# A two-layer macaron block on eight cores: first projections of the linear attention among the down products, turns and sums in other places, and outputs ahead of states

### Which function is being tuned?

```python
# layer 0
x = x + 0.5 * ffn0(layernorm(x))          # hidden size 3072, int weights / 127
x = x + linear_attention(layernorm(x))    # 16 heads of 64, causal
x = x + 0.5 * ffn0(layernorm(x))
# layer 1
x = x + 0.5 * ffn1(layernorm(x))
x = x + softmax_attention(layernorm(x))   # one head of 1024, not causal
x = x + 0.5 * ffn1(layernorm(x))

def ffn(x):
    return (silu(x @ wg.T) * (x @ wu.T)) @ wd.T

def linear_attention(x):                  # for each head, step by step in t
    q, k, v = softplus(x @ Wq.T) + EPS, softplus(x @ Wk.T) + EPS, x @ Wv.T
    kv = kv + outer(k_t, v_t); z = z + k_t
    out_t = (q_t @ kv) / (q_t @ z + EPS)
    return out @ Wo.T
```

### What was edited?

The first projections of the linear attention (tile 0: two halves each of k, q and v) are issued behind the down products 6, 7, 9, 10, 14 and 15 of the last group of f = 0, into the banks 6 and 7, with their softplus on ScalarE and VectorE beside it; the buffers of q, k, v move, as two sets that are LSET apart, so that the first set lies where the last group's hidden values are read first (slabs are renumbered). In the DMA queue the turns of k and q of tile 0 stand among those of XT. In the group-0 part of f = 0, 2 and 3 six down products instead of eight stand ahead of the quads, and the first quad waits for its differences behind its first products. The statistics, layer norms, turns, sums and differences of group 0 are handed out in other places (for f = 0 the turns of tiles 8 to 11 one unit earlier, each normalization one turn earlier). In the linear attention a group's outputs are issued ahead of its states; the outputs keep the signal p_os and no longer wait for the addition before, the states wait for it and have a signal p_st. For f = 3 the loads of chunks 1, 2 and 3 wait, besides, for the turns of probabilities 13, 14 and 15 of 16. Uses of the helpers dve_mn, dve_fin, act_ex, act_ln and act_vev replace the same code inside the attention; they are left out of this cut, but for their new waits.

```diff
--- before.py
+++ after.py
@@ -37,7 +37,7 @@
       ((6144, 7168, 8192), (9216, 10240, 11264)),
       ((43008, 44032, 47104), (48128, 22528, 23552)))
 WD = (0, 36864, 36864, 36864)
-SLAB = (((6144, 8192), (10240, 12288), (14336, 16384)),
+SLAB = (((8192, 6144), (10240, 14336), (12288, 16384)),
         ((43008, 45056), (47104, 0), (2048, 4096)),
         ((43008, 45056), (47104, 0), (2048, 4096)),
...
@@ -46,7 +46,8 @@
 
 
 WK, WQ, WV, WO = 24576, 32768, 40960, 0
-QT, KT, QTK, KTK, V65 = 8192, 10240, 12288, 14336, 16384
+QT, KT, QTK, KTK, V65 = 8192, 9216, 10240, 11264, 12288
+LSET = 6176
 AM, OTK, OT, SBD = 18464, 20000, 21024, 51200
 
...
@@ -71,7 +72,10 @@
 
 GROUPS = ((0, 1, 2), (3, 4, 5), (6, 7))
 KQ = {"k0": 0, "k1": 1, "q0": 2, "q1": 3}
-STEPS = [(s, 0) for s in ("k0", "k1", "q0", "q1", "v0", "v1")]
+
+STEP0 = ("k0", "k1", "q0", "q1", "v0", "v1")
+BEHIND0 = {6: "k0", 7: "k1", 9: "q0", 10: "q1", 14: "v0", 15: "v1"}
+STEPS = []
 for _t in range(15):
...
@@ -191,17 +195,19 @@
         else:
             e.wait_ge(XD[n % 4], 16 * (n // 4 - 3))
 
+
+    EARLY = (6, 0, 6, 6)
+
     def ffn_order(f):
 
 
         for j in range(12):
             yield (0, j // 2, j % 2) if f == 1 else (0, j % 6, j // 6)
-        if f != 1:
-            for i in range(8):
-                yield 0, i
+        for i in range(EARLY[f]):
+            yield 0, i
         for p in range(3):
             yield 0, p, 1, "q"
-        for i in range(0 if f == 1 else 8, NTL):
+        for i in range(EARLY[f], NTL):
             yield 0, i
         for g in (1, 2, 3):
...
@@ -272,7 +278,7 @@
     def turned_after(f, w):
 
         if f == 0 and len(w) == 3:
-            return (None, None, 4, 5, 6, 7, None, None, None, 8, 9, 10, 11)[NUNIT[0][w]]
+            return (None, None, 4, 5, 6, 7, None, None, 8, 9, 10, 11, None)[NUNIT[0][w]]
         if f == 0 and len(w) == 2 and w[0] == 0 and w[1] < 4:
             return 12 + w[1]
         return None
@@ -361,14 +367,19 @@
             for i in range(8, NTL):
                 x_there(e, 16 * FLN[f] + i)
         e.wait_ge(S["v_as"], 5 * (12 * f + n + 1))
-        e.wait_ge(S["v_bs"], 10 * f + (10 if g else 8))
+        if g:
+            e.wait_ge(S["v_bs"], 10 * f + 10)
         for s in range(2):
             ffn_freed(e, f, use + s)
             m2(s).then_inc(S["p_m2"], 1)
             m5(s).then_inc(S["p_m5"], 1)
             if k:
                 e.wait_ge(S["v_w2"], 2 * k - 1 + s)
+            if n == 0:
+                e.wait_ge(S["v_bs"], 10 * f + 4)
             m1(s).then_inc(S["p_m1"], 1)
+        if n == 0:
+            e.wait_ge(S["v_bs"], 10 * f + 8)
         for s in range(2):
             e.wait_ge(S["a_s2"], 2 * k + s + 1)
...
@@ -411,6 +422,8 @@
             ffn_freed(e, f, use)
             if len(w) == 2:
                 pe_down(e, f, use, w)
+                if f == 0 and w[0] == 3 and w[1] in BEHIND0:
+                    pe_proj(e, BEHIND0[w[1]], 0)
             else:
                 pe_gate(e, f, use, w)
...
@@ -423,12 +436,21 @@
 
 
     def step_bank(kind, t):
+        if t == 0 and kind in STEP0:
+            return 6 + STEP0.index(kind) % 2
         if kind[0] == "o" and t >= 14:
             return 3 if (kind, t) == ("o1", 15) else 2
         return (2, 0, 1)[NSTEP[(kind, t)] % 3]
 
     def step_freed(e, kind, t):
 
+        if t == 0 and kind in STEP0:
+            s = STEP0.index(kind)
+            if s < 2:
+                e.wait_ge(S["v_w2"], 42)
+            else:
+                e.wait_ge(S["v_sp"], s - 1)
+            return
         if kind[0] == "o" and t >= 14:
             if (kind, t) == ("o0", 14):
...
@@ -482,7 +507,7 @@
             if m3:
                 e.wait_ge(S["v_mask"], m3)
             for k, pr in enumerate(GROUPS[g]):
-                o = (t % 2) * 1024 + pr * 128
+                o = (t % 2) * LSET + pr * 128
                 for par in range(2):
                     q = slice(64 * par, 64 * par + 64)
                     c = par * 512 + k * 128
@@ -501,12 +526,10 @@
             e.wait_ge(S["v_mask"], m3 + 1)
             if m3 >= 2:
                 e.wait_ge(S["v_norm"], m3 - 1)
-            if m3:
-                e.wait_ge(S["v_sadd"], min(m3, 45))
             for k, pr in enumerate(GROUPS[g]):
                 v = V65 + (t % 2) * 1040 + pr * 130
                 o = k * 132
-                e.matmul(bank(6 + m3 % 2)[:, o:o + 130], u(QT + (t % 2) * 1024 + pr * 128, 128),
+                e.matmul(bank(6 + m3 % 2)[:, o:o + 130], u(QT + (t % 2) * LSET + pr * 128, 128),
                          u(SBD + pr * 130, 130), start=True, stop=False,
                          skip_group_check=True)
                 for par in range(2):
@@ -514,17 +537,22 @@
                                  u(AM + (m3 % 2) * 768 + par * 384 + k * 128, 128),
                                  u(v + par * 64, 65),
                                  start=False, stop=par == 1, skip_group_check=True)
-                if t < 15:
-                    m = e.matmul(bank(3)[:, k * 129:k * 129 + 129],
-                                 u(KTK + (t % 2) * 1024 + pr * 128, 128), u(v, 129),
-                                 start=True, stop=True)
             m.then_inc(S["p_os"], 1)
-
-
-        for i, kind in enumerate(("k0", "k1", "q0", "q1", "v0", "v1")):
-            proj(kind, 0)
+            if t == 15:
+                return
+            if m3:
+                e.wait_ge(S["v_sadd"], m3)
+            for k, pr in enumerate(GROUPS[g]):
+                m = e.matmul(bank(3)[:, k * 129:k * 129 + 129],
+                             u(KTK + (t % 2) * LSET + pr * 128, 128),
+                             u(V65 + (t % 2) * 1040 + pr * 130, 129), start=True, stop=True)
+            m.then_inc(S["p_st"], 1)
+
+
         for t in range(15):
             proj("k0", t + 1)
+            if t == 0:
+                e.wait_ge(S["v_res"], 63)
...
@@ -772,10 +800,10 @@
                 continue
             g, h, b = w
             act_silu(e, f, use, w)
-            if f == 0 and NUNIT[0][w] in (1, 7, 12):
+            if f == 0 and NUNIT[0][w] in (1, 6, 11):
 
                 for i in range(4):
-                    act_rs(e, {1: 4, 7: 8, 12: 12}[NUNIT[0][w]] + i)
+                    act_rs(e, {1: 4, 6: 8, 11: 12}[NUNIT[0][w]] + i)
             if f == 1 and use == 4:
...
@@ -786,32 +814,46 @@
             for i in range(13 if f == 0 else NTL):
                 act_rs(e, 16 * (FLN[f] + 1) + i)
                 act_apply(e, 16 * (FLN[f] + 1) + i)
+                if f == 0 and BEHIND0.get(i + 1, "v")[0] != "v":
+                    act_ex(e, BEHIND0[i + 1], 0)
+                    act_ln(e, BEHIND0[i + 1], 0)
+
+    def act_ex(e, kind, t):
+        q = 4 * t + KQ[kind]
+        e.wait_ge(S["p_q"], q + 1)
+        if q >= 3:
+            e.wait_ge(S["v_sp"], q - 2)
+        else:
+            e.wait_ge(S["v_hs"], 21)
+        e.activation(tmp(q % 3), bank(step_bank(kind, t)),
+                     AF.Exp).then_inc(S["a_ex"], 1)
+
+    def act_ln(e, kind, t):
+        q = 4 * t + KQ[kind]
+        e.wait_ge(S["v_mn"], q + 1)
+        a = tmp(q % 3)
+        e.activation(a, a, AF.Ln, bias=1.0).then_inc(S["a_ln"], 1)
+
+    def act_vev(e, kind, t):
+        half = int(kind[1])
+        e.wait_ge(S["p_v"], 2 * t + half + 1)
+        if t == 0:
+            e.wait_ge(S["p_dn"], 56)
+        if t >= 2:
+            e.wait_ge(S["p_st"], 3 * t - 3)
+        e.activation(ap3(U, UW, V65 + (t % 2) * 1040 + half * 520, [[65, 8], [1, 64]]),
+                     bank(step_bank(kind, t)).rearrange("p (h n) -> p h n", h=8),
+                     AF.Copy).then_inc(S["a_v"], 1)
...
@@ -1039,21 +1078,24 @@
                 dve_aggr(e, n - 1)
             if i == 15:
                 dve_aggr(e, n)
+            if f == 0:
+                for k in (i - 1, i):
+                    if BEHIND0.get(k, "v")[0] != "v":
+                        (dve_fin if k < i else dve_mn)(e, BEHIND0[k], 0)
 
     def dve_beside_unit(e, f, un):
 
         if f == 0:
             if un <= 4:
                 dve_apply(e, 3 + un)
-            if un in (4, 5, 6, 7, 9, 10, 11, 12):
-                i = un + (4 if un < 8 else 3)
+            if 3 <= un <= 6 or 8 <= un <= 11:
+                i = un + (5 if un < 7 else 4)
                 e.wait_ge(SX[i], 16)
                 dve_stats(e, i)
-            if un in (8, 9):
-                dve_apply(e, 2 * un - 8)
-                dve_apply(e, 2 * un - 7)
-            if 6 <= un <= 8:
-                dve_sum_x(e, f, 0, un - 6)
+            if un in (7, 8, 9, 10, 12):
+                dve_apply(e, min(un + 1, 12))
+            if un in (5, 6, 7):
+                dve_sum_x(e, f, 0, un - 5)
             if un >= 8:
                 dve_sum_w(e, f, 0, un - 8)
...
@@ -1064,16 +1106,12 @@
         if 6 <= un <= 10:
             dve_sum_w(e, f, 0, un - 6)
         if f == 1:
-            if 7 <= un <= 9:
-                dve_sum_x(e, f, 0, un - 7)
-            elif un == 10:
```

(114 more changed lines are left out.)

### What did one profiled run look like?

How to read it: one execution, slowest core, us unless ns; L and a number is a source line. 1 busy time by engine, 2 the same in 40 slices (tenths; PEclk the granted TensorE clock), 3 DMA queues, 4 the chain that set the end, 5 groups by cost and what they waited for, 6 DMA issues and landing times.

```text
span 2608.4 us, 36686 instructions; the slowest of 8 cores (2591.0 to 2608.4 us)
## 1 busy us (share of the span) xinstructions
PE 2516.6 (96%) x12384; PEld 1143.0 (44%) x12384; DVE 1631.3 (63%) x2248; ACT 633.9 (24%) x1090; POOL 74.5 (3%) x130
## 2 busy tenths in 40 slices
PE   6799999979999999999999999999999999999999
PEld 3344444434444444444444444444444444444444
DVE  5576566847776766666766666683244346666665
ACT  4212111444443111112611211251121121121120
POOL 0000000000000000000000000000000000000000
PEclk9899999989999999999999999999999999999999
DMA  8042212763336522324514322354011352432213
GB/s 204 1 73 49 41 33 41 119 91 60 65 62 86 77 39 39 41 33 57 94 18 68 49 41 33 43 92 60 17 25 33 65 87 50 67 49 41 33 25 129
DMA packets 204193, 151.92 MB, mean 58 GB/s; under 512 B 171248, under 2 KB 171376, under 8 KB 204016
## 3 DMA queue, kind: packets, MB, share of 16 engines
q0 software_dynamic: 30384, 90.19, 23.2%
q1 hardware_dynamic: 173632, 59.40, 11.5%
HBM read 189.41 MB, written 8.39 MB: 76 GB/s over the span
## 4 chain that ended last, share of the span: by engine, by line
PE 87%; DMA 3%; DVE 3%; issue 3%; ACT 2%; SPq 1%; DVEq 0%; ACTq 0%; POOLq 0%
PE P L329 39%; PE P L393 23%; PE P L462 5%; PE P L651 4%; PE P L639 4%; PE P L303 2%; PE P L312 2%; PE P L580 2%; PE P L616 2%; PE P L473 1%; DMA U<-U 1%; PE P L595 1%; DMA U<-gu_h 1%; SPq L1456 1%; DMA R<-x 1%
## 5 line engine op out<-in xcount | busy, mean ns | idle before, releaser
L393 PE MATMUL P<-U 128*128 128x512 bf16 x3072 | 676.3, 383 | 8.6 <-DVE U L1024 8.6
L329 PE MATMUL P<-XT,U 128*128 128x512 bf16 x2688 | 623.3, 380 | 9.4 <-DVE XT L951 7.2
L329 PE MATMUL P<-U 128*128 128x512 bf16 x2016 | 478.2, 380 | 1.3 <-ACT U L748 0.8
L393 PEld LDWEIGHTS P<-U 128*128 128x128 bf16 x3072 | 302.8, 99 | 377.6 <-issue 22.7
L1032 DVE SCALAR_TENSOR_TENSOR R<-P,R 128x1024 f32<-128x1024 f32 x256 | 311.4, 1217 | 249.1 <-PE P L393 249.1
L329 PEld LDWEIGHTS P<-XT,U 128*128 128x128 bf16 x2688 | 262.6, 98 | 330.2 <-issue 16.4
L329 PEld LDWEIGHTS P<-U 128*128 128x128 bf16 x2016 | 193.6, 98 | 245.2 <-issue 28.3
L744 ACT ACTIVATE SS<-P 128x512 f32<-128x512 f32 x168 | 100.3, 597 | 688.2 <-PE P L329 680.0
L1018 DVE TENSOR_TENSOR SS<-P,SS 128x1024 f32<-128x1024 f32 x168 | 204.8, 1223 | 62.9 <-PE P L329 62.9
L1010 DVE TENSOR_TENSOR U<-U,P 128x1024 bf16<-128x1024 bf16 x84 | 102.6, 1222 | 187.3 <-PE P L329 184.5
L462 PE MATMUL P<-U,XT 128*128 128x512 bf16 x768 | 181.6, 387 | 3.0 <-DVE U L1144 2.5
(11 more groups left out here) (93 smaller groups left out, 1646.1 us busy)
## 6 DMA issues: line engine op xcount, KB each, us to landing
U<-gu_h POOLq DMA_DIRECT2D x96, 512.0 KB, 7.8
U<-dn_h POOLq DMA_DIRECT2D x16, 1536.0 KB, 14.1
R<-x SPq DMA_DIRECT2D x16, 512.0 KB, 18.0
y<-R SPq DMA_DIRECT2D x16, 512.0 KB, 2.6
U<-wk_h POOLq DMA_DIRECT2D x2, 1024.0 KB, 8.7
U<-wv_h POOLq DMA_DIRECT2D x1, 2048.0 KB, 23.8
U<-wo_h POOLq DMA_DIRECT2D x1, 2048.0 KB, 18.3
U<-wv_h POOLq DMA_DIRECT2D x2, 1024.0 KB, 9.7
```

The source lines that it names most:

```text
L329: m = e.matmul(out, u(w0 + dc * 128, 128), mov(dc), start=start and dc == 0, stop=stop and dc == 3, skip_group_check=True)
L393: m = e.matmul(pr[:, half * 512:half * 512 + 512], u(hid(f, h, b) + (i % 4) * 128, 128), u(WD[f] + h * 1024 + half * 512, 512), start=h == ...
```

### What were the times without the change?

| | us |
|---|---|
| time, median of 3 runs | 2606.04 (2605.65 to 2606.24) |
| profiled execution, its own time | 2609.9 |
| its span on the slowest core | 2608.4 |
| PE busy | 2516.6 (96%) |
| DVE busy | 1631.3 (63%) |
| ACT busy | 633.9 (24%) |
| span of the eight cores | 2591.0 to 2608.4 |

### What did the forecast say?

TensorE was taken to bound the kernel, busy 2516.6 of 2608.4 us. Terms 14 + 14 + 9 + 5 + 7 = 49, less 5 for replacement waits, gave 2606 - 44 = 2562 us, range 2548 to 2582.

### Did it help?

New time over old: 0.9846, so faster.

The kernel takes 2565.82 us after the change (median, 2564.91 to 2567.45) and 2606.14 us before it, timed beside it: a ratio of 0.9846, 95% interval 0.9829 to 0.9863, or 40 us less.

The account below looks back on a forecast made before the run.

Parts of the forecast that it names:

- The likeliest side: Whole kernel: faster, given a chance of 0.94, against 0.03 within 0.2% and 0.03 slower.
- the start of the linear attention: First projections fill the down products, TensorE still stands about 7 us for tile 0's turn: net gain about 9 us.
- The opening: Opening of the first feed-forward stage: normalizing a turn earlier gives back idle time and lowered clock, about 14 us.
- The down products behind the quads and the sums: Fillers cover 8.6 us waits for last hidden values, earlier sums much of 7.2 us before first quads; with clock about 14.
- The forecast's own account of how the kernel might lose: First projections stall far longer, clock falls, state's wait adds on 45 groups, VectorE too full: 2615 us; slower 0.03.
- The states: Linear attention: outputs no longer wait for the addition, states still do; of 14.2 us about 5 go.
- The turns of probabilities: Softmax attention: spread loads stop the slow turn of probabilities, 5.4 us idle and the clock at 0.93; about 7 us.
- new waits: Whole kernel: 5 us taken off the summed gain for waits that take the place of those removed.

### Why was the prediction right in its time and wrong in two of its terms?

The forecast was 2562 us (2548 to 2582), and the kernel takes 2565.8. The likeliest side and the range held, but that the time came within 4 us is luck, as two errors met: the start of the linear attention, counted as a gain of 9 us, was a loss of 10 to 13, and the waits around the quads, counted at 14 us, gave 25.

**What made the kernel faster** is that TensorE hardly stands any more for tiles, sums and hidden values in the feed-forward stages, nor for a turn of probabilities, and so no longer falls to the low clock behind those waits. By the means of the eight cores 22.1 us lie ahead of the first stage's last down products (478.6 to 456.6 us), all of them between its first down product and its second group of quads, and 24.0 behind the linear attention; the stretch between them grew by 4.7 us. These add up to 41.4 us, against 40 by the times. The largest part that a run of its own shows is the opening: with its turns, normalizations and down products alone put back the kernel took 2583 us instead of 2566.

**The opening** was forecast at 14 us. Put back, it cost 15.4 us in the stretch up to the first stage's last down products (472.0 against 456.6 us), of which 2.9 us is the wait for the last hidden values that I had counted elsewhere: 12.5 us, about right. The reasoning that the idle time (turns waited 9.1 us there) brings a lower clock with it held: the stretch has a granted clock of 0.90 before, 0.92 with the opening put back and 1.00 after. That VectorE is close to full there, as the forecast had it, the trace does not show: it was busy 38.5 of 66.6 us, and had room for the earlier normalizations. The clock has two levels, 1.2 and 2.4 GHz: the down products between the waits took 4.44 us for twelve before and 2.75 after. The Trainium skill, "TensorE: Matmul & The Clock Gate", section "What's actually happening", says that activity releases the throttle and that idleness brings the low level; the traces agree.

**The down products behind the quads and the sums** were forecast at 14 us, and this term was too small. Outside the opening, the first stage gained 22.1 - 15.4 = 6.7 us, and 2.9 more as said. In the later stages the means of the eight cores give 3.5 us up to the first quads of the second stage and 2.9 in the rest of it, 4.6 in the third stage and 5.0 in the last: with the first stage 25.5 us. The forecast named the clock behind these waits but gave it no room: the idle time that it named, 8.6 us at the last hidden values and 7.2 at the first quads, is by itself more than 14. Of it 15.0 us went (0.8 stay), and the other 10 are mostly products that ran slower behind the waits: in the third stage before, the eight down products behind a wait of 2.9 us took 22.57 us, where the eight ahead of its quads took 20.88. Not every wait did this: behind the same wait in the first stage the slowest core's eight took 20.88. These parts were read from traces and not tried one by one.

**The start of the linear attention** was the step that failed. I saw that the first turned tile comes late (TensorE waited 9.5 us for it, 7 were forecast), and still counted a net gain of 9 us because the products fill the gap behind the down products. They do not: the first scores came 68.2 us after the first of those down products, against 65.5 before. The gap of 7.3 us that TensorE had stood before the first scores moved ahead, to the first projection, and took the low clock with it (its eight products took 3.57 us instead of 1.89). And a new wait followed that I had not looked for. The load of Wo starts when the down products end; with the projections among them that is also when the scores begin, so that the last early turn, 15.8 us long beside the load, held up ScalarE, then VectorE, and then TensorE for 13.8 us at the addition to the state, against 3.4 before. With the projections behind the down products again the kernel took 2552 us, 14 less. With only the Wo load put behind that turn it took 2558 us, and the stretch lost 7.4 us. With both edits the stretch was 325.0 us, against 325.8 with the load alone moved: where the load keeps off that turn, the place of the projections is worth next to nothing. So the loss is that of the early projections together with the load, not either alone. The forecast's own account of how the kernel might lose, turns, weight loads and softplus queueing behind each other at the first projections, is in part what happened there, at 10 to 13 us, too little to make the kernel slower. The Trainium skill, "DMA: Bandwidth & Descriptors", section "Issuing engines are not separate DMA queues", says that transfers started by sync and by gpsimd run on the same 16 DMA engines and interleave; the traces agree, as the turn from the sync queue took 15.8 us beside GpSimd's load and 3.85 us without it.

**The states** were forecast at 5 us. With the wait for the addition put ahead of the outputs again, the stretch took 5.4 us more (338.6 against 333.2) and the steady waits went from 3.8 to 8.6 us. The outputs fill part of each wait, as argued. The time itself rose by 4 us, within what the intervals leave open. The place of this wait may not be all that the states won: with the six projections behind the down products the stretch took 320.3 us against 328.6 before the change, 8.2 less (before rounding), in which the states' own signal, their order and the new buffers have their part; these were not tried one by one, and they are why the loss at the start is given as 10 to 13 us.

**The turns of probabilities** were forecast at 7 us. From the third stage's last down products to the first product of the last stage the mean of the eight cores fell by 8.2 us (410.3 to 402.1); before, each core waited 2.0 to 7.5 us for turned probabilities, and after the change none did. With the four loads together again six cores waited 1.8 to 4.7 us there and needed 6.1 us more. The mechanism is right, the size is about what was said, and it differs from core to core.

**The sum.** 12.5 + 25.5 - 10.1 (the 4.7 us that the middle stretch grew and the 5.4 us that the states won in it) + 5.4 + 8.2 gives 41.5 us, against 41.4 by the means of the eight cores, 40 by the times and 44 forecast. The forecast's 44 had 5 us taken off for new waits; the 9.5 us at the first projection and the 13.8 us at the addition to the state were more than that.

### What carries over to other kernels?

Filling a gap with work helps only if the inputs of that work are there: when the filler waits for the same late tile, the gap moves and keeps its length. Before moving work ahead, list the transfers that are triggered by the end of what it is moved into, here a weight load that starts with the last down product, and look at which turns they now meet. A wait of 2 to 3 us can cost more than its length, since the clock may fall behind it (here by 1.7 us over eight down products in one place, by nothing in another), so count the products behind it at their measured length as well.

### What was not expected of the hardware?

The turn of one tile by DMA, 3.0 us long at the shortest in the trace after, took 15.8 us beside a weight load of 2 MB, and TensorE's own row for the wait that followed names VectorE and not the load. And the same later load, worth 7.4 us with the projections early, cost 4.7 us with them behind (320.3 to 325.0 us), since it then met the turns of k and q (16.65 and 12.72 us to landing instead of 3.24 and 3.11) and not that of the last tile: what counts is which turn a load meets, not whether it meets one.
